# All pairs of heads projected behind the last weighing, into the banks of the scores

## The edit

The step at which the projection begins (`PROJECT_FROM`) and the three projections in the steps go. Behind the steps all four pairs are projected one after the other, into the first quarter of each of the four banks of `scores`; pair 0 now starts the accumulation in every bank. VectorE's final addition reads the banks of `scores`. The sampling behind the first attention had its warming matmuls (`keep_clock`, their result is not used) write `front`, which lies in banks of `scores`; they now write another bank. Count and order of all other instructions stay.

```diff
--- before.py
+++ after.py
@@ -174,7 +174,6 @@
 WARM_XHAT, WARM_PARTS = 3, 3
 WARM_FIRST = 6
 BOTH_FROM = 5
-PROJECT_FROM = UNITS - CHUNKS + LEAD + 3
 
 
 def scores_of_step(k):
@@ -347,8 +346,8 @@
                 if j == 0:
                     pe.wait_ge(S["normed"], pair + 1)
                 rows = slice(32 * j, 32 * j + PAIR_DIM)
-                return pe.matmul(banks[0:C, j, QUARTER:], proj[rows, pair % 2, pair // 2, :],
-                                 out_pairs[rows, pair, :], start=(pair == 0 and j < RING), stop=(pair == PAIRS - 1),
+                return pe.matmul(scores[j // 2][0:C, j % 2, 0:QUARTER], proj[rows, pair % 2, pair // 2, :],
+                                 out_pairs[rows, pair, :], start=(pair == 0), stop=(pair == PAIRS - 1),
                                  skip_group_check=True)
 
             if here:
@@ -400,16 +399,11 @@
                     do("tensor before the weighing", pe)
                 if weighed_in_step(k) is not None:
                     weigh(weighed_in_step(k))
-                if k == PROJECT_FROM:
-                    do("tensor before the projection", pe)
-                    pe.wait_ge(S["ring_taken"], turn_item(UNITS) + 1)
-                if 0 <= k - PROJECT_FROM < 2 * (PAIRS - 1) and (k - PROJECT_FROM) % 2 == 0:
-                    for j in range(QUARTERS):
-                        project((k - PROJECT_FROM) // 2, j)
-
-            ins = None
-            for j in range(QUARTERS):
-                ins = project(PAIRS - 1, j)
+
+            do("tensor before the projection", pe)
+            for pair in range(PAIRS):
+                for j in range(QUARTERS):
+                    ins = project(pair, j)
             ins.then_inc(S["projected"], 1)
 
         def scalar(act):
@@ -536,7 +530,7 @@
             dve.wait_ge(S["projected"], 1)
             for i in range(HALVES):
                 dve.scalar_tensor_tensor(out=x[:, half(i)].rearrange("p (b n) -> p b n", n=QUARTER),
-                                         in0=banks[0:C, 2 * i:2 * i + 2, QUARTER:], scalar=proj_bias,
+                                         in0=scores[i][0:C, :, 0:QUARTER], scalar=proj_bias,
                                          in1=x[:, half(i)].rearrange("p (b n) -> p b n", n=QUARTER), op0=ALU.add, op1=ALU.add
                                          ).then_inc(S["added"], 1)
 
@@ -667,7 +661,7 @@
 
         def tensor(pe):
 
-            norm.tensor(pe, kv_ps[0][0:C, 0:2], front[:, 0, :])
+            norm.tensor(pe, kv_ps[0][0:C, 0:2], kv_ps[1][:])
             keep_clock(pe, warm, kv_ps[1][:], WARM_ROWS)
             pe.wait_ge(S["rows_ready"], 1)
             for m, (g, y, n) in enumerate(ALL_PIECES):
```

## What the kernel has to compute

```python
def _L0_conv_ref(x, w_qkv, b_qkv, w_proj, b_proj):
    ...
    q, k, v = (qkv[0], qkv[1], qkv[2])
    attn = jnp.einsum('bhnd,bhmd->bhnm', q, k) * scale
    attn = jax.nn.softmax(attn, axis=-1)
    out = jnp.einsum('bhnm,bhmd->bhnd', attn, v)
    out = jnp.transpose(out, (0, 1, 3, 2)).reshape(b, c, h, w)
    out = jnp.einsum('bchw,oc->bohw', out, w_proj) + b_proj[None, :, None, None]
    return out
...
x = x + _L0_conv_ref(_gn(x), ...)
x = x + _L1_conv_ref(_gn(x), ...)   # attention over sampled keys and values
x = x + _L2_conv_ref(_gn(x), ...)   # scan over positions and a 3x3 convolution
x = x + _L3_conv_ref(_gn(x), ...)   # depthwise convolutions
```

## The kernel as it stood

| | us |
|---|---|
| median of 3 executions (lowest to highest) | 392.77 (392.04 to 394.51) |
| the profiled execution's own time | 393.25 |
| its span on the slowest core, core 0 (the other cores: 385.3 to 388.9) | 391.2 |
| TensorE busy in the span | 349.3 (89%) |
| VectorE | 303.2 (77%) |
| ScalarE | 205.2 (52%) |
| GpSimd | 46.9 (12%) |

### One profiled run, no edit

One profiled execution on the slowest core, in us unless ns is written; L12 is line 12 of the kernel. 1 busy time (PEld: TensorE's weight loads), 2 busy tenths in 40 slices (PEclk: granted clock), 3 DMA queues, 4 the chain that ended last, 5 costly groups with the idle time before them and its releaser, 6 DMA issues. The chain is left out here.

```text
span 391.2 us, 7130 instructions; the slowest of 8 cores (385.3 to 391.2 us)
## 1 busy us (share of the span) xinstructions
PE 349.3 (89%) x2881; PEld 161.4 (41%) x2887; DVE 303.2 (77%) x554; ACT 205.2 (52%) x251; POOL 46.9 (12%) x81
## 2 busy tenths in 40 slices
PE   7998999999989799998998999999896799979993
PEld 2455333333333253564554333333332333335683
DVE  4576999999970538787678999999912499998882
ACT  2362777876778224402444776777774369630311
POOL 7960000000000000175000000000000300000000
PEclk9999999999999699999999999999998699996998
DMA  7297000000010010000692000000000999910001
GB/s 187 51 240 169 3 0 3 3 1 3 4 34 15 0 42 3 0 0 3 157 230 46 1 3 3 1 3 2 3 3 2 102 123 124 122 14 0 2 3 42
DMA packets 42824, 17.04 MB, mean 44 GB/s; under 512 B 38344, under 2 KB 40040, under 8 KB 42792
## 3 DMA queue, kind: packets, MB, share of 16 engines
q1 hardware_dynamic: 42456, 16.32, 24.9%
q10 hardware_dynamic: 336, 0.27, 0.3%
HBM read 6.96 MB, written 0.68 MB: 20 GB/s over the span
## 5 line engine op out<-in xcount | busy, mean ns | idle before, releaser
L476 DVE TENSOR_REDUCE l_maxima<-l_banks 128x1 f32<-128x512 f32 x256 | 162.0, 679 | 13.6 <-PE l_banks L304 11.9
L451 ACT ACTIVATE l_probs<-l_scores 128x1024 f32<-128x1024 f32 x128 | 127.8, 1025 | 46.4 <-PE l_scores L328 46.4
L340 PE MATMUL l_banks<-l_probs,v_ext_sb 128*32 128x256 f32 x1024 | 81.4, 391 | 0.3 <-ACT l_weighed L445 0.3
L328 PE MATMUL l_scores<-q_swapped_sb,k_swapped_sb 64*128 64x512 f32 x138 | 54.1, 454 | 4.3 <-DMA q_swapped_sb<-l_shift 2.9
L304 PE MATMUL l_banks<-k_stack_sb,q_stack_sb 64*128 64x512 f32 x128 | 50.4, 456 | 0.7 <-DVE k_stack_sb L470 0.7
L304 PE MATMUL l_banks<-k_swapped_sb,q_swapped_sb 64*128 64x512 f32 x128 | 49.8, 454 | 0.2
L328 PE MATMUL l_scores<-q_stack_sb,k_stack_sb 64*128 64x512 f32 x118 | 47.4, 459 | 2.5 <-ACT l_probs L451 2.5
L340 PEld LDWEIGHTS l_banks<-l_probs,v_ext_sb 128*32 128x32 f32 x1024 | 20.4, 108 | 41.7 <-ACT l_probs L451 23.9
L328 PEld LDWEIGHTS l_scores<-q_swapped_sb,k_swapped_sb 64*128 64x128 f32 x138 | 21.7, 184 | 30.6 <-issue 22.3
L563 POOL TENSOR_TENSOR two_heads_sb<-l_turned,l_inv 128x96 f32<-128x96 f32 x16 | 5.6, 349 | 215.0 <-DVE l_inv L509 215.0
L328 PEld LDWEIGHTS l_scores<-q_stack_sb,k_stack_sb 64*128 64x128 f32 x118 | 18.6, 184 | 30.2 <-issue 18.0
(11 more groups left out here) (261 smaller groups left out, 448.5 us busy)
## 6 DMA issues: line engine op xcount, KB each, us to landing
toeplitz_sb<-taps_rows SPq DMA_DIRECT2D x4, 1152.0 KB, 21.0
q_swapped_sb<-q_stack_sb SPq DMA_DIRECT2D x16, 256.0 KB, 5.5
k_swapped_sb<-k_stack_sb SPq DMA_DIRECT2D x16, 256.0 KB, 5.9
w_conv_sb<-conv SPq DMA_DIRECT2D x1, 432.0 KB, 6.6
x_quads_sb<-xhat_sb SPq DMA_DIRECT2D x4, 96.0 KB
out<-x_sb SPq DMA_DIRECT2D x2, 192.0 KB, 2.1
w_sb<-w SPq DMA_DIRECT2D x2, 144.0 KB, 5.2
proj_sb<-proj SPq DMA_DIRECT2D x16, 18.0 KB
```

The lines of the kernel that those rows point to most:

```text
L328: ins = pe.matmul(scores[u % 2][:, i, :], rows(1, h)[:, c * P:(c + 1) * P], rows(0, h)[:, half(i)], start=True, stop=True)
L340: ins = pe.matmul(pv[32 * j:32 * j + 32, 0:QUARTER], v_ext[:, c, h, :], probs[:, u % PROBS, j * QUARTER:(j + 1) * QUARTER], start=(c == 0) ...
L451: act.activation(probs[:, u % PROBS, :], scores[u % 2][:].rearrange("p i n -> p (i n)"), ACT.Exp).then_inc(S["exp_done"], 1)
L476: ins = dve.tensor_reduce(maxima[:, h % 2, c, i:i + 1], ring[r % RING][:], AX.X, ALU.max)
```

## Timing with the edit

Change in run time: -0.98%.

The changed kernel takes 389.74 us (median of 8 executions, 388.13 the lowest); the kernel before, timed beside it, takes 394.23 us (8 executions, 392.04 to 394.56). The two medians differ by 4.5 us, 1.1%. The ratio of the two kernels is 0.9902, with a 95% interval of 0.9879 to 0.9925, which is 1.0% or about 3.9 us, so the gain is known no closer than that. The profiled execution took 390.33 us.

What follows compares the result with a forecast made beforehand. The tail of each attention, TensorE and ScalarE steps then a serial chain, was to give 1.5 + 0.5 = 2.0 us, 4.0 for both; with part of 1.0 us at the convolution, 388.4 us, range 386.6 to 390.9.

Steps and rivals of the forecast that it cites:

- The steps: Tail of each attention: without three projections in the steps, the last weighing should end 0.99 + 0.5 = 1.5 us sooner.
- The three projections hidden in the wait: Behind the last weighing: the same three projections, some 1.9 us, fit inside the 2.13 us in which TensorE waits anyway.
- The danger that was named: Clock falls behind the weighing or in the norm's gap: four projections cost 4 x 1.18 us, time about 393.5 us.
- The last projection at the full clock: End of each attention: TensorE busy until just before it, so full clock instead of 0.50, 0.5 us less.
- The convolution behind the first attention 1.0 us earlier: Sampling: if the clock stays up, warming matmuls end in time, for 1.0 us more; only part was counted.
- The fear that the pause for the norm: Behind the first attention: a gap of over 1 us while the norm is computed, so only part of the third gain counted.
- The second attention's end was called too far from the next block: Behind the second attention a new block starts after a gap too long for the third gain of 1.0 us.

## Looking back

### Why the prediction was right, and where it missed

The time was forecast at 388.4 us, 4.4 us less than before. It was measured at 389.74 us: 4.5 us less than the median of the kernel before beside it, 3.8 us less than that of its 19 later executions, and 1.0% less by the ratio (0.9902, interval 0.9879 to 0.9925). The interval leaves open on which side of 1% the gain lies.

The main cause is that three of the four projections per attention moved. They left the last steps of the pipeline, in which TensorE and ScalarE each work about 1.0 us and ScalarE had to wait for TensorE, and went into the wait behind the last weighing of the values, in which TensorE had nothing to do. That shortened the steps by 1.68 us per attention, 3.36 of the 3.94 us that the stages gained. The place in the wait is needed too. With all four projections put behind that wait instead of three into it, the kernel took 393.67 us against 393.5 us before, although the steps were as short as in the changed kernel. With the same order, but the results accumulated in the banks that the kernel before used, it took 388.98 us, so the change of banks has no measurable part in it.

- **The steps: right, slightly too small.** Taking three projections out of them was counted as 1.5 us per attention, from ScalarE's two gaps of 0.39 and 0.60 us and from half of the double weighing of 1.07 us at the end. From the last maxima to ScalarE's last copy of the weighed values it was 1.68 us on the mean of the cores, in each attention (15.49 to 13.81 us, 15.48 to 13.80 us), with the cores within 0.07 us of each other.
- **The three projections hidden in the wait: right.** They were counted as 1.9 us inside the 2.13 us in which TensorE waits; they took 1.55 us, and 0.65 us of idle time are left. The danger that was named, a clock that falls behind the weighing, did not come: at a granted clock of 1.00 the last projection took 0.69 us on all cores.
- **The last projection at the full clock, 0.5 us less in both attentions: right in the mechanism, wrong in its reach.** It fell from 1.18 to 0.69 us where the clock had fallen. From the copy to VectorE's addition to x, 3.31 or 3.32 us became 2.82 us on six of eight cores in the first attention, but on one alone in the second. The mean gain was 0.39 and 0.07 us, not 0.5 twice. The step that failed was to read this from one core, core 0, which was the slowest and the only one with the full delay in both places.
- **The convolution behind the first attention 1.0 us earlier: the same error.** The warming matmuls ahead of it had been slowed by the half clock. The gain came true on core 0, where the stretch from the addition to the convolution fell from 7.63 to 6.66 us, but the other seven cores already stood at 6.66 us before. The mean gain is 0.12 us. The fear that the pause for the norm, 1.59 us without a matmul, would lower the clock again and cost part of this did not come true on any core.
- **The second attention's end was called too far from the next block to matter for its clock: wrong.** The clock does fall in that gap, before as after. But TensorE now works longer and rests later, so the half clock also ends later (6.7 us after the block's first statistics instead of 4.6, on the mean of the cores) and covers more of the scan's projections: from those statistics to the first scan it took 8.03 us instead of 7.00 us. Two runs show that this is the clock. In the kernel before, with only eight warming matmuls added in the wait behind the last weighing, so that TensorE rests later, the same stretch took 8.09 us. In the changed kernel, with seven warming matmuls over the change of blocks, it took 6.68 us, and the kernel 387.46 us.

Worked out with the measured sizes, the mean core gains 3.94 us, gives 1.03 us back at the scan and gets 0.23 us back behind it, 3.1 us. Over the executions that the ratios count, the mean over the cores of their spans fell by 3.5 us (388.16 to 384.66) and the span of the slowest core by 4.4 us (390.70 to 386.30). The metric is the slowest core, and delays that only some cores had may be what makes it gain more than the mean; that is argued, not shown. A run that bears on it is the one with the old order and eight warming matmuls in the wait: it took 391.92 us, ratio 0.9957, its slowest core's span fell by 0.6 us, and its mean span did not move. The rest of its 1.6 us lies outside the spans and stays open.

The forecast of up to 5.0 us, cut to 4.4 us, had two terms too large, one slightly too small, and a loss put at nothing. That the total still came so close is in part luck.

### What to carry to other kernels

Work that fits into a wait of its own engine can be had there for nothing: here 1.55 us of projections in a wait of 2.13 us. The same work in a step whose engines take turns (here TensorE and ScalarE, about 1.0 us each) cost 1.68 us. So look for the serial chain behind the loop and put such work beside it. Read a stage on all cores before you price it, and ask what the metric takes: a delay that one core has can set the slowest core and hardly show in the mean. When TensorE ends its work later, look past the next gap for the place where the half clock now lies.

### What the runs showed of the hardware

- The clock fell at different moments on the cores for the same program and the same wait. Before the change, in the wait of 2.13 us ahead of the last projection, it had fallen on six cores in the first attention and on one in the second (on one more in each it fell during the projection). With the four projections late, 32 records took 1.98 us on one core and 3.65 us on another, behind the same wait of 2.22 us.
- With eight warming matmuls in that wait and the old order, the granted clock stayed at 1.00 through the first attention's end on all 8 cores, where it had fallen on seven. This agrees with the Trainium skill, "TensorE: Matmul & The Clock Gate", section "What's actually happening", which has the throttled state as the default and activity as what releases it.
- The rest behind the first attention in which TensorE waits for the norm's statistics (1.59 us on core 6 of the changed kernel) lowered the clock on no core of that profile; warming matmuls stand on both sides of it, at a granted clock of 1.00.
- The four matmuls of one projection, of 24 rows each on four row groups, ran side by side: their eight records, of about 374 to 452 ns each at the full clock, took 0.69 us together.
